# Projection, norm, routing and row stores of a batch moved from a stage of their own into the attention stage

### Which function is being tuned?

```python
h = x + attention(rms_norm(x, norm1_w), Wq, Wk, Wv, Wo)     # 16 heads in 4 groups, causal
h = h + moe(rms_norm(h, norm2_w), router_w, router_b, W1, b1, W2, b2, W3, b3)
# attention ends in   out @ Wo
# moe begins with
logits = x @ router_w + router_b                             # 8 experts
topv, topi = jax.lax.top_k(logits, 2)
topw = jax.nn.softmax(topv, axis=-1)
```

### Which lines change?

The work of a batch from the transpose to the list of places now stands inside the loops of `attn_core`. A table gives each step a turn, counted from the round after the batch's last unit: steps A and H are transpose and projection, Y and L transpose and logits, R the places. Their PSUM results take turns in the ring `ps1` in place of banks of their own; A and Y are copied out by ScalarE, the rest is read by VectorE. Batches 0, 1 and 2 therefore run during units of the next batch, and their row stores follow, two for every four turns from turn 52 on. Batch 3 runs in two added rounds at the end of the core, that hold nothing else. The stage `attn_out` keeps batch 3's 16 row stores, the totals and the list of tiles. There is one row buffer in place of four, so a batch's norm waits for the stores of the batch before. In the first layer the 64 stores that clear the arena go out 16 a unit in units 0 to 3, in place of 4 a unit in all 16. The operations of ranks, picks and weights are the same as before and left out here.

```diff
@@ -439,6 +451,30 @@
 
             return SLOTS * u + q + LEAD
 
+
+
+        AT = {("A", 0): 0, ("A", 1): 2, ("H", 0): 8, ("H", 1): 10, ("power",): 12, ("normed", 0): 18, ("normed", 1): 20,
+              ("Y", 0): 24, ("Y", 1): 26, ("L",): 32, ("ranks",): 34, ("picks",): 36, ("exp",): 38, ("R",): 42}
+        SEND = 52
+        BANKED, BY_ACT = ("A", "H", "Y", "L", "R"), ("A", "Y")
+
+        def steps(u, q):
+
+            out = []
+            for b in range(NB):
+                d = SLOTS * (u - GROUPS * (b + 1) - 1) + q
+                out += [(b,) + step for step, at in AT.items() if at == d]
+            return out
+
+        def sends(u, f):
+
+            out = []
+            for b in range(NB - 1):
+                d = SLOTS * (u - GROUPS * (b + 1) - 1) + HPG * f - SEND
+                if 0 <= d < HPG * TB and d % HPG == 0:
+                    out.append((b, d // HPG))
+            return out
+
...
         def rounds():
 
 
...
-            for u in range(NUNIT + 1):
+            for u in range(NROUND):
...
                         number["unit", u - 1, int(q == TURN_P)] = len(number)
+                    for step in steps(u, q):
+                        if step[1] in BANKED:
+                            number[step] = len(number)
                     if fill_at(u, q) < NFILL:
                         number["fill", fill_at(u, q)] = len(number)
             return number
 
         number = rounds()
+        by_act = [len(key) > 1 and key[1] in BY_ACT for key in number]
+
+        def turns_copied(n):
+
+            return sum(by_act[0:n + 1])
+
+        def turns_read(n):
+
+            return n + 1 - turns_copied(n)
+
+        def await_turn(eng, n):
+
+            if by_act[n]:
+                eng.wait_ge(s_p1a, turns_copied(n))
+            else:
+                eng.wait_ge(s_p1r, turns_read(n))
...
                 pool.memset(zero[:, :, :], 0.0).then_inc(s_zero, 1)
+            def power(b):
+                pool.wait_ge(s_hv, b + 1)
+                pool.tensor_tensor(rstd[:, :], var[:, :], net.mhalf[:, 0:TB], ALU.pow).then_inc(s_pow, 1)
+
+            def send(b, i):
+                if i == 0:
+                    pool.wait_ge(s_ix, b + 1)
+                    if prepare and b == 0:
+                        pool.wait_ge(s_zst, 16 * 2 * NPAIR)
+                for k in range(2):
+                    home = bass.IndirectOffsetOnAxis(ap=idx[:, k, i:i + 1], axis=0)
+                    pool.indirect_dma_start(out=net.arena[:, :], out_offset=home, in_=y[:, i, :],
+                                            in_offset=None).then_inc(net.s_ar[b % 2], 16)
+
             split_maxima(0)
-            for u in range(NUNIT):
+            for u in range(NROUND):
                 for f in range(NF):
+                    for q in range(HPG * f, HPG * f + HPG):
+                        for b, step, *_ in steps(u, q):
+                            if step == "power":
+                                power(b)
+                    for b, i in sends(u, f):
+                        send(b, i)
...
                 maxima(u)
                 if prepare:
-                    for c in range(4):
-                        clear_rows(4 * u + c)
+                    if u < 4:
+                        for c in range(16):
+                            clear_rows(16 * u + c)
                     if u in last:
                         e = last.index(u)
...
-                    pe.wait_ge(s_p1r, n - ROWS + 1)
+                    await_turn(pe, n - ROWS)
...
+            def route(b, step, *half):
+
+                if step not in BANKED:
+                    return
+                n = number[(b, step) + half]
+                bank = ps1[n % ROWS]
+                h = half[0] if half else 0
+                await_turn(pe, n - ROWS)
+                if step == "A":
+                    await_turn(pe, number["unit", GROUPS * (b + 1) - 1, h])
+                    for i in range(4):
+                        ins = pe.transpose(bank[:, i * P:(i + 1) * P], net.AO[:, b * TB + 4 * h + i, :], net.identf[:, :])
+                elif step == "H":
+                    await_turn(pe, number[b, "A", h])
+                    for i in range(4):
+                        c = (4 * h + i) * P
+                        ins = pe.matmul(bank[:, i * P:(i + 1) * P], aoT[:, c:c + P], net.w["Wo"][:, :], start=True, stop=True)
+                elif step == "Y":
+                    pe.wait_ge(s_y, 2 * b + h + 1)
+                    for i in range(4):
+                        ins = pe.transpose(bank[:, i * P:(i + 1) * P], y[:, 4 * h + i, 0:D], net.identf[:, :])
+                elif step == "L":
+                    await_turn(pe, number[b, "Y", 1])
+                    for i in range(TB):
+                        c = b * S + i * P
+                        ins = pe.matmul(bank[:, i * NE:(i + 1) * NE], net.yT[:, c:c + P], net.w["router_w"][:, :], start=True, stop=True)
+                else:
+                    pe.wait_ge(s_pk, b + 1)
+                    out = place(bank)
+                    before = seen[:, b % 2, :].rearrange("p (o e) -> p o e", o=1).to_broadcast([P, TB, NE])
+                    ins = pe.matmul(out, net.oneb[:, :], before, start=False, stop=True, skip_group_check=True)
+                ins.then_inc(s_p1f, 1)
+
             for x in range(LEAD):
                 pass1(x)
                 if x == FIRST:
                     turn_maxima(0)
-            for u in range(NUNIT + 1):
+            for u in range(NROUND):
                 for q in range(SLOTS):
                     if q == TURN_M and u + 1 < NUNIT:
...
                         turn_unit(u - 1, 1)
+                    for step in steps(u, q):
+                        route(*step)
...
         def _(act):
-            for u in range(NUNIT + 1):
+            def route(b, step, *half):
+
+                if step == "exp":
+                    act.wait_ge(s_lgm, b + 1)
+                    act.activation(ex[:, :, :], lm[:, :, :], ACT.Exp).then_inc(s_e, 1)
+                if step not in BY_ACT:
+                    return
+                n, h = number[(b, step) + half], half[0]
+                act.wait_ge(s_p1f, n + 1)
+                if step == "A":
+                    if b:
+                        act.wait_ge(s_p1f, number[b - 1, "H", h] + 1)
+                    out = aoT[:, h * BANK:(h + 1) * BANK]
+                else:
+                    out = net.yT[:, b * S + h * BANK:b * S + (h + 1) * BANK]
+                act.activation(out, ps1[n % ROWS][:, :], ACT.Copy).then_inc(s_p1a, 1)
+
+            for u in range(NROUND):
                 for q in range(SLOTS):
...
+            def project(b, h):
+
+                n = number[b, "H", h]
+                i0 = b * TB + 4 * h
+                U = net.U[:, i0:i0 + 4, :]
+                dve.wait_ge(s_p1f, n + 1)
+                dve.tensor_tensor(U, ps1[n % ROWS][:, :].rearrange("p (i d) -> p i d", d=D), U, ALU.add).then_inc(s_p1r, 1)
+                dve.wait_ge(s_p1r, turns_read(n))
+                for i in range(4):
+                    ins = dve.bn_stats(stats[:, 4 * h + i, :], U[:, i, :])
+                ch.link(ins)
+                if h == 0:
+                    return
+                for i in range(TB):
+                    ins = dve.bn_aggr(mv[:, i, :], stats[:, i, :])
+                ch.link(ins)
+                ch.link(dve.tensor_tensor(msq[:, :], mv[:, :, 0], mv[:, :, 0], ALU.mult))
+                dve.scalar_tensor_tensor(var[:, :], msq[:, :], RMS_EPS, mv[:, :, 1], ALU.add, ALU.add).then_inc(s_hv, 1)
+
+            def normed(b, h):
+
+                dve.wait_ge(s_pow, b + 1)
+                if b and h == 0:
+                    dve.wait_ge(net.s_ar[(b - 1) % 2], 16 * 2 * TB * ((b - 1) // 2 + 1))
+                for i in range(4 * h, 4 * h + 4):
+                    ins = dve.scalar_tensor_tensor(y[:, i, 0:D], net.U[:, b * TB + i, :], rstd[:, i:i + 1],
+                                                   net.w["norm2_w"][:, :], ALU.mult, ALU.mult)
+                ins.then_inc(s_y, 1)
+
+            def logits(b):
+
+                n = number[b, "L"]
+                dve.wait_ge(s_p1f, n + 1)
+                rbias = net.w["router_b"][:, :].rearrange("p (o e) -> p o e", o=1).to_broadcast([P, TB, NE])
+                psL = ps1[n % ROWS][:, 0:TB * NE].rearrange("p (i e) -> p i e", e=NE)
+                dve.tensor_tensor(lg[:, :, :], psL, rbias, ALU.add).then_inc(s_p1r, 1)
+                dve.wait_ge(s_p1r, turns_read(n))
+                ch.link(dve.tensor_reduce(top[:, :, :], lg[:, :, :], AX_X, ALU.max))
+                dve.tensor_tensor(lm[:, :, :], lg[:, :, :], top[:, :, :].to_broadcast([P, TB, NE]),
+                                  ALU.subtract).then_inc(s_lgm, 1)
...
+            def locate(b):
+
+                n = number[b, "R"]
+                dve.wait_ge(s_e, b + 1)
...
+                dve.tensor_copy(row[:, :, D + 2:D + 4], net.w["ids"][:, b * TB:(b + 1) * TB, :])
```

(156 more changed lines are left out.)

47 lines of the change are left out of this document (3 added, 44 removed).

### Where does the old version spend its time?

The page is one execution under the profiler, slowest core; times in us unless marked ns, Lnnn a source line. Parts: engine busy times, 40 slices in busy tenths (PEclk is TensorE's granted clock), DMA queues, the critical chain, the costliest instruction groups (busy, mean ns, idle before and its releaser), DMA issues. The chain is left out here.

```text
span 2828.6 us, 37778 instructions
## 1 busy us (share of the span) xinstructions
PE 2285.4 (81%) x12282; PEld 1088.8 (38%) x12282; DVE 2241.5 (79%) x4736; ACT 1587.5 (56%) x2440; POOL 1450.9 (51%) x1156
## 2 busy tenths in 40 slices
PE   3699999736994598898888988776699999844995
PEld 2133333434883233333333333233133333333884
DVE  5699999354876399999999999946599999354875
ACT  4177777503663565656646656424277777602663
POOL 5133332173443189889988998854112222263443
PEclk9599999857997699999999999997599999956998
DMA  2333432015763155555555555520200000014774
GB/s 70 102 117 111 142 128 86 18 51 188 236 226 135 44 181 179 175 186 173 176 184 178 183 181 174 179 82 19 79 20 28 24 26 20 2 42 168 234 231 171
DMA packets 126644, 349.91 MB, mean 124 GB/s; under 512 B 33072, under 2 KB 42480, under 8 KB 119536
## 3 DMA queue, kind: packets, MB, share of 16 engines
q1 hardware_dynamic: 115216, 324.14, 34.3%
q0 software_dynamic: 9984, 20.99, 2.0%
q10 hardware_dynamic: 1248, 2.36, 0.3%
HBM read 284.24 MB, written 63.18 MB: 123 GB/s over the span
## 5 line engine op out<-in xcount | busy, mean ns | idle before, releaser
L1809 POOL TENSOR_TENSOR ms_hc<-ms_hs,ms_Cs 128x1024 f32<-128x1024 f32 x256 | 620.1, 2442 | 61.6 <-DVE ms_hs L1775 31.3
L1527 PE MATMUL ms_psY<-ms_hc,identf 128*128 128x512 f32 x1024 | 509.9, 622 | 37.7 <-POOL ms_hc L1809 37.2
L1775 DVE TENSOR_TENSOR_SCAN ms_hs<-ms_dA,ms_psB 128x1024 f32<-128x1024 f32 x208 | 475.5, 2286 | 8.2 <-ACT ms_dA L1691 1.0
L694 ACT ACTIVATE f0c_probs<-f0c_ps 128x512 f32<-128x512 f32 x576 | 309.0, 600 | 128.1 <-PE f0c_ps L609 125.5
L694 ACT ACTIVATE f1c_probs<-f1c_ps 128x512 f32<-128x512 f32 x576 | 309.0, 600 | 113.7 <-PE f1c_ps L609 111.0
L1691 ACT ACTIVATE ms_dA<-ms_delta,ms_negA 128x1024 f32<-128x1024 f32 x208 | 235.0, 1141 | 131.2 <-DVE ms_hs L1775 131.1
L1527 PEld LDWEIGHTS ms_psY<-ms_hc,identf 128*128 128x128 f32 x1024 | 195.0, 197 | 249.3 <-issue 149.2
L1769 DVE TENSOR_TENSOR ms_psB<-ms_psB,ms_du 128x1024 f32<-128x1024 f32 x208 | 252.1, 1212 | 3.5 <-PE ms_psB L1517 2.5
L592 PE MATMUL f1c_ps<-f_KS,f_QS 48*128 48x512 bf16 (+3 forms) x768 | 216.6, 348 | 24.5 <-PEq L1947 19.0
L592 PE MATMUL f0c_ps<-f_KS,f_QS 48*128 48x512 bf16 (+3 forms) x768 | 216.2, 348 | 23.2 <-PEq L1947 18.0
L715 DVE CUSTOM_DVE_ANT_0 f1c_masked<-f1c_ps,f1c_cmask 128x384 f32<-128x384 f32 (+3 forms) x512 | 215.4, 487 | 3.1 <-PE f1c_ps L592 1.4
(11 more groups left out here) (425 smaller groups left out, 4511.7 us busy)
## 6 DMA issues: line engine op xcount, KB each, us to landing
ms_Cs<-c_rows SPq DMA_DIRECT2D x256, 512.0 KB, 4.4
f_experts<-expert_parts SPq DMA_DIRECT2D x46, 1536.0 KB, 7.2
ms_Bs<-c_rows SPq DMA_DIRECT2D x48, 512.0 KB, 3.8
token_rows<-f0c_zero SPq DMA_DIRECT2D x64, 272.0 KB
f_tokens<-token_rows SPq DMA_DIRECT2D x46, 272.0 KB, 2.9
expert_parts<-f0c_parts SPq DMA_DIRECT2D x8, 1536.0 KB, 7.6
f_QS<-q_parts SPq DMA_DIRECT2D x128, 48.0 KB
f_QS<-q_parts SPq DMA_DIRECT2D x192, 32.0 KB
```

The costliest lines, as they stand in the source:

```text
L694: act.activation(probs[:, hu, f % 3, 0:w], ps2[n % 3][:, 0:w], ACT.Exp, scale=DK ** -0.5).then_inc(s_ex, 1)
L1527: ins = pe.matmul(psY[:, hf], net.identf[:, :], hc[k % HCR][:, hf], start=(n == 0), stop=(n == NS - 1), skip_group_check=True)
L1775: dve.tensor_tensor_scan(hs[k % HSR][:, way], decay[:, way], fed[:, way], 0.0, ALU.mult, ALU.add).then_inc(s_sc, 1)
L1809: pool.tensor_tensor(hc[k % HCR][:, :], hs[k % HSR][:, :], Cs[k % CR][:, :], ALU.mult).then_inc(s_hc, 1)
```

### How fast was the old version?

| what | before |
|---|---|
| median of 3 runs (lowest to highest) | 2830.32 us (2829.64 to 2838.18) |
| the profiled execution, its span | 2830.4 us, 2828.6 us |
| busy in the span: PE, DVE, ACT, POOL | 2285.4, 2241.5, 1587.5, 1450.9 us |
| granted TensorE clock, mean | 0.898 |

### What did the forecast say?

GpSimd was taken to bound the stage behind the core, TensorE and VectorE together the core; 64 us saved less 46 us added a layer gave 18, 36 in all, so 2794 us, range 2758 to 2826.

### What happened to the run time?

The edit cost 0.89% of the run time.

The changed kernel takes 2857.32 us (median of 5 runs, 2851.43 to 2860.66) against 2830.32: a ratio of 1.0089, 95% interval 1.0069 to 1.0109. It is slower by about 27 us, where 36 us less were forecast. The profiled execution took 2860.61 us, its span is 2858.9.

A forecast was written before the change was run, and what follows sets the result against it.

The forecast's parts named there:

- GpSimd's stores set the pace behind the core: Behind the core: GpSimd's row stores, about one every 1.3 us, limit the stage; moving 48 of 64 saves 64 us a layer.
- VectorE's work of a moved batch: In the core: each of three batches brings VectorE 12.5 us, 37.5 us in all, with 14 us idle in 361.
- the core would grow by 46 us: In the core, per layer: VectorE's 37.5 us, partly overlapped TensorE work and some waits for copies and masks make 46 us.
- TensorE's share: In the core: TensorE's added work, estimated at 7 us a batch, overlapping only partly.
- TensorE's steps would overlap partly: In the core: TensorE's 7 us a batch overlaps only partly, because three banks hold little work ahead.
- the sum: Per layer: 64 us saved behind the core against 46 us added in it, net 18 us, 36 in all.
- The sentence for the other side: In the core: 37.5 and 21 us sum, plus 4 us stall a batch: 70 against 64, 2842 us; slower's chance 0.08.

### Why was the prediction wrong?

The main cause: projection, norm and routing had been nearly free where they stood, hidden behind GpSimd's queue of row stores, and in the core they were not. With the steps in the core and all stores left behind it, the core grew by 64 to 65 us a layer, and the stage behind shrank by only 7.5 us in the first layer (123.8 to 116.3) and 9.1 in the second. The stores themselves were the good half of the move: in the core they cost 11 to 13 us there and take 60 us off the stage behind. Both together take 67.5 and 69.8 us from that stage and add 83.5 and 78.1 us to the core.

- That GpSimd's stores set the pace behind the core, and that with 48 fewer of them the stage saves about 64 us a layer: right in mechanism and close in size, 67.5 and 69.8 us, about 60 of them by the stores.
- That VectorE's work of a moved batch, 12.5 us, would land in full on a busy engine: right in mechanism, low in size. VectorE was busy for 14.3 us more for batch 0 in the second layer, and for 42.8 us more in the whole core in place of 37.5. With 8.4 us of it taken away, that batch got 9.8 us cheaper.
- That the core would grow by 46 us, with 37.5 from VectorE and 8.5 for everything else: this is the step that failed. The core grew by 83.5 and 78.1 us, and what is not VectorE's busy time came to 40.6 and 35.2 us a layer and not 8.5. The 8.5 us stood for all waits and for TensorE's share, put at 7 us a batch or 21 in all, so that most of this share was taken as overlapped. TensorE was in fact busy for 39.0 and 45.1 us more, matmuls that ran longer at a lower clock included, and 8.0 us of the first layer's 40.6 are bunched clearing stores. Three runs size parts of it for batch 0 of the second layer, where VectorE stood idle 9.3 us longer than before: without the stores the idle time is 2.9 us less (masks behind the stores, with TensorE waiting 2.2 us for them), with three of four moved transposes and projections and seven of eight logit matmuls left out 3.4 us less, with less of VectorE's own work 1.5 us less. They are not parts of an exact sum, and what makes up the rest stays open.
- That TensorE's steps would overlap partly: far less than the sum assumed. With the busy time of their lines cut from 6.9 to 2.8 us, the batch got 3.1 us cheaper. Before the change TensorE was busy for 345 and VectorE for 347 of 361 us, so neither had room. Finer pieces over 75 turns in place of 43 left a batch at 25.1 us against 23.6.
- The clearing stores, 16 a unit in units 0 to 3 of the first layer, had no price in the sum. They cost 8.0 us. SyncE starts them, and the small store and reload of the row maxima wait in the same queue. Sixteen took it 9.97 us to start, where four took 1.9. Ahead of and in the unit from 215.79 to 246.93 us it was starting transfers without a gap from 209.79 to 235.97 us (SyncE's timeline: start us, length us):

```profile
211.01 9.97 SPq L627 DMA_DIRECT2D token_rows<-f0c_zero  x16
...
236.07 0.32 SPq L602 DMA_DIRECT2D max_parts<-f0c_nmT  x1
239.44 1.18 SPq L608 DMA_DIRECT2D f_QS<-max_parts  x4
```

  VectorE had the maxima ready at 229.80 us, so their store started 6.3 us late; before the change it started 0.03 us after they were ready. The reload came 1.9 us later still after its store than before, for a reason that stays open. In that unit, which took 31.1 us in place of 25.4, TensorE's waits hold (us, times, longest):

```profile
PE f0c_ps L687 <- DMA f_QS<-max_parts: 4.3, 1, 4.3
```

- The sentence for the other side, that the added work of both engines simply sums and the masks wait, at 70 us a layer against 64: that came nearest, at 83.5 and 78.1 us. Its 4 us a batch for the stores fit, as they cost 13.1 us for three batches in the second layer; its 21 us for TensorE were low. The chance was put at 0.08 although the rows showed both engines at 96%. A sum of both engines' work was the likelier case there.

The granted clock is not the main cause. In the two cores TensorE ran at the lower of its two levels, 1.2 in place of 2.4 GHz, for about 47 and 68 us in all, in stretches of 3.4 to 17.1 us, and never before the change. Some stretches came after a wait, as the one at 439.5 us after the 2.98 us for a bank. Others, at 2364.6 us and the longest one at 2490.9 us, came about 1 us after a batch's 16 logit matmuls (128x8, 1.95 us in all), with no wait of TensorE in the rows between. But in the run with less of VectorE's work the second layer's core had only 3.4 us of the lower level and was still 43.9 us longer than before, 26.1 us of it not VectorE's busy time, against 35.2 in the changed kernel. How much the clock costs in the batches where it was lowest (28.3 us for batch 2 of the second layer, at 0.86) was not separated.

### What carries over to other kernels?

Ask of every piece that is moved what it was hidden behind: the steps here cost next to nothing behind the stores, and only the stores paced the stage. In a stage where two coupled engines are both over 95% busy, price added work near the sum of what both get, not as the larger one: here VectorE got 42.8 us and TensorE 45.1, and the core grew by 78.1. If such work must go in, try it where one of the two is idle: the batch whose later steps fell behind the last fill cost 19.8 us in place of 28.3, part of which may be the clock. And look at the queue that starts the transfers: bulk stores put in front of a small one that an engine needs make it late by the time that starting them takes.

### What did the runs show of the hardware?

VectorE's comparisons of two inputs in SBUF took 1.12 and 1.00 us in the core, and 0.68 and 0.69 in batch 3's chain, where GpSimd was idle. In the core GpSimd's masks ran at the same moment, and they too took longer, 0.87 us each in place of 0.61 (timeline of the changed kernel, first with the comparisons of batch 1 beside them, then without):

```profile
435.51 1.73 POOL L592 TENSOR_SCALAR_AFFINE_SELECT f0c_probs<-f0c_probs 128x512 f32<-128x512 f32 x2 [3.03 <-ACT f0c_probs L834]
```

```profile
431.26 1.22 POOL L592 TENSOR_SCALAR_AFFINE_SELECT f0c_probs<-f0c_probs 128x512 f32<-128x512 f32 x2 [1.66 <-ACT f0c_probs L834]
```

The Trainium skill says in GPSIMD Engine Reference (1. Specifications) that GpSimd shares its SBUF interfaces with VectorE, and that instructions of VectorE with two inputs in SBUF contend for them; the trace agrees, and the two comparisons' 0.7 us are part of why the 12.5 us that VectorE's work of a batch had been put at became 14.3.
